# Heads mixed in transposed form in the narrow attention blocks of a decoder megakernel

## The chip, the cores and the metric

The kernel runs on one core of a Trainium2 chip. The metric is the device time of one execution in microseconds. Before the change it took 1531.8 us (median of three runs, 1526.64 to 1531.86). The profiled execution is one of these executions of the kernel before; all times of instructions below come from it.

## The reference

The input is 32 sequences of 64 tokens with 128 features (2048 rows), plus a context of the same shape for cross attention. Four decoder layers follow one another: attention, cross attention and a feed-forward part (local attention with GLU, two mixtures of experts, an FP8 layer), each with a residual sum and a layer norm. The change touches six of the attention blocks, all with 16 heads of 8 features, here called narrow. Cut to what matters, one of them computes:

```python
q, k, v = x @ wq + bq, src @ wk + bk, src @ wv + bv     # src is x or the context; q, k rotated in L0 and L3
sim  = einsum("bhid,bhjd->bhij", heads(q), heads(k)) / sqrt(8) + mask
attn = softmax(sim)                                     # 64 x 64 for each of 16 heads
out  = einsum("bhij,bhjd->bhid", attn, heads(v))        # 64 x 8 for each head
x    = layernorm(x + merge(out) @ wo + bo)              # L3_CROSS has no wo
```

Everything here is float32, except the masks.

## The kernel before

The state (2048 x 128) stays in SBUF as 16 tiles of 128 rows; a tile holds two sequences. Two tiles are worked on side by side, stream 0 and stream 1, each with its own scratch space (`arena`) and its own four PSUM banks (`ps0`, `ps1`). The order of the work is written out by hand for each engine, and semaphores tie the engines together. Fifteen phases run one after another: L0_ATTN, L0_CROSS, F0_ATTN, F0_GLU, F1_ATTN, F1_GLU, L1_ATTN, L1_CROSS, L1_MOE, L2_ATTN, L2_CROSS, L2_MOE, L3_ATTN, L3_CROSS, L3_FP8. Narrow are L0_ATTN, L1_CROSS, L2_ATTN, L2_CROSS, L3_ATTN and L3_CROSS.

In a narrow phase, `piped3` (L332) issues for each turn (one pair of tiles) a `body(tail, middle, front)`: the front pair is turned and projected, the middle pair gets its scores and softmax, the tail pair is mixed, projected and normed. Eight turns make a phase, and phases of one run follow without a drain. On each engine the steps are:

- TensorE (`narrow_tensor`): for each stream the mix of the tail (`mix`, L620), then values, mask and scores of the middle; then the transposes of the front's x, the transposes of the tail's heads (L647), the projections, the transposes of the probabilities (L465) and the output projection with `wo`.
- VectorE (`narrow_vector`): for each stream `normal_heads` of the tail (L775, L777), then row maxima (L442) and subtraction (L444) of the middle; then the front's queries and keys, and the tail's residual sum (L410) with its statistics.
- ScalarE: values copied out of PSUM (L696), exponentials (L452), copies of the turned probabilities (L459) and of the turned heads (L708), the norm (L716).
- GpSimd (POOL): the keys spread over the heads (L538), the residual, and the power for the norm (L383).

The mix of a tile takes the turned probabilities as weights. For a pair of heads j and a sequence b it multiplies a 128x64 block of them with 18 columns: 8 values of the even head, 8 of the odd head, and two columns (`own_half`) which add up the probabilities of each. The rows of the result are queries. VectorE then inverts 16 sums a row and multiplies; TensorE transposes the heads, ScalarE copies them, and `wo` follows. L3_CROSS has no `wo`: its residual sum reads the heads directly.

`by_tile_steps` (L302) orders the other tiled phases in half turns. Where one phase ends and the next begins it issues the last steps of the old one among the first steps of the new one. After a GLU phase (`ahead`, L316) the old phase's last steps come in pairs.

Of the kernel before, what the change touches and what calls it, by code (L numbers as in the profile page):

```python
# [27 lines left out]
ALU = mybir.AluOpType  # L28
# [43 lines left out]
TURNED_BACK = (L0_CROSS,) + tuple(p for p in NARROW if p != L3_CROSS)  # L72
# [10 lines left out]
    "heads_turned": TURNED_BACK, "headsT_ready": WIDE + TURNED_BACK,  # L83
    "y_ready": tuple(p for p in FINISHED if p != L3_CROSS),
# [34 lines left out]
def program(nc, packs, dram, out):  # L119

    with ExitStack() as ctx:
# [74 lines left out]
        own_half = sb("own_half", [P, 2])  # L196
# [105 lines left out]
        def by_tile_steps(eng, parts):  # L302
# [193 lines left out]
        def values8(s):  # L496
            return big(s, 4, 2 * 8 * 18).rearrange("p (x c) -> p x c", x=16)
# [7 lines left out]
        def mixed_heads(s):  # L505
            return bank(s, 1, 0, 8 * 18).rearrange("p (j c) -> p j c", j=8)
# [12 lines left out]
        def narrow_pool(pool):  # L519
            def run(phases):  # L520
# [10 lines left out]
                if phases[0] == L0_ATTN:  # L531
                    pool.wait_ge(tables_ready, 1)
                    blank_values()
                    pool.wait_ge(x_loaded, 16)
# [40 lines left out]
        def narrow_tensor(pe):  # L575
            def run(phases):
# [2454 lines left out]
```

## Time and profile before

| | |
|---|---|
| median of the runs | 1531.8 us |
| the profiled execution, its own time | 1531.8 us |
| its span | 1530.0 us |
| TensorE matmul busy | 1246.4 us, 81% |
| VectorE busy | 1068.6 us, 70% |
| ScalarE busy | 750.6 us, 49% |
| POOL busy | 881.5 us, 58% |
| chain that ended last | PE 41%, DVE 20%, POOL 16%, issue 13%, ACT 6%, DMA 3% |

PE is TensorE, PEld its weight loads, DVE VectorE, ACT ScalarE, POOL GpSimd. L with a number is a line of the kernel; L345 is the helper that issues every plain matmul, so its rows are told apart by their operands. The shares are means over fifteen phases with different limits, so what a change in one phase is worth is read from that phase's turns. A float32 matmul stands as two records in the counts of PE, a float32 transpose as one.

### The profile page before, as it was taken

To read this page: it belongs to the slowest core of one execution; us is meant where nothing else is said; L and a number is where in the kernel's file an instruction comes from. 1 tells how busy PE (TensorE), PEld (TensorE's weight loads), DVE (VectorE), ACT (ScalarE), POOL (GpSimd) and SP (SyncE) were. 2 spreads that over 40 slices of the span, in tenths; PEclk is the share of its full clock that TensorE was granted. 3 is DMA by queue.
4 is the path that set the end of the run, shared out by engine and by line. 5 is a ranking of instruction groups with operands and counts; after the bars stand their busy time and mean duration, and the time that the engine had idled before them with its cause. 6 is when DMAs were issued, how large, how long until landed. Compare 5 with 4: busy or idle time off the path is not lost.

```text
span 1530.0 us, 38481 instructions
## 1 busy us (share of the span) xinstructions
PE 1246.4 (81%) x13889; PEld 864.4 (56%) x13889; DVE 1068.6 (70%) x2494; ACT 750.6 (49%) x1609; POOL 881.5 (58%) x1114
## 2 busy tenths in 40 slices
PE   7988878887879868689997898774999894899771
PEld 5656645556746557456665565672666663566540
DVE  6876858994679957578885575434777744887874
ACT  3554435554545544244554464343566642556555
POOL 3643448993379955456664563574566633466654
PEclk9999979997989989799999998796999977999995
DMA  9400000000000000000000000115000012000000
GB/s 352 132 1 1 0 0 1 0 0 24 0 1 0 0 1 14 6 2 1 0 0 1 1 0 28 32 46 183 1 1 1 1 37 64 1 0 2 0 0 28
DMA packets 32468, 36.81 MB, mean 24 GB/s; under 512 B 4451, under 2 KB 29283, under 8 KB 31626
## 3 DMA queue, kind: packets, MB, share of 16 engines
q1 hardware_dynamic: 30410, 32.14, 6.3%
q0 software_dynamic: 1984, 3.67, 0.9%
q8 instruction: 47, 0.77, 0.2%
q14 instruction: 27, 0.22, 0.0%
HBM read 26.63 MB, written 9.18 MB: 23 GB/s over the span
## 4 chain that ended last, share of the span: by engine, by line
PE 41%; DVE 20%; POOL 16%; issue 13%; ACT 6%; DMA 3%; POOLq 1%; DVEq 0%; SPq 0%; ACTq 0%
PE ps L345 34%; DVE maxima L442 4%; PE ps L465 4%; POOL arena L538 3%; DVE arena L444 3%; POOL inv_norm L919 3%; POOL arena L924 2%; ACT arena L452 2%; PE ps L839 2%; POOL rstd L383 1%; DVE sq_sum L1058 1%; DMA moe_back<-arena 1%; ACT arena L1249 1%; ACT arena L1015 1%; DVE gate L1825 1%
## 5 line engine op out<-in xcount | busy, mean ns | idle before, releaser
L345 PE MATMUL ps<-arena 64*64 64x64 f32 (+5 forms) x7921 | 399.6, 274 | 25.6 <-ACT arena L459 8.5
L345 PEld LDWEIGHTS ps<-arena 64*64 64x64 f32 (+3 forms) x7921 | 266.1, 143 | 157.7 <-issue 131.9
L538 POOL TENSOR_TENSOR arena<-arena,w_const 128x1024 f32<-128x1024 f32 x96 | 182.3, 1901 | 138.3 <-DVE arena L759 65.8
L442 DVE TENSOR_REDUCE maxima<-ps 128x16 f32<-128x1024 f32 (+1 forms) x144 | 159.1, 1105 | 100.1 <-PE ps L345 100.1
L452 ACT ACTIVATE arena<-arena 128x1024 f32<-128x1024 f32 (+1 forms) x144 | 138.5, 962 | 114.3 <-DVE arena L444 114.0
L444 DVE TENSOR_TENSOR arena<-ps,maxima 128x1024 f32<-128x1024 f32 (+1 forms) x144 | 159.3, 1106 | 4.9
L465 PE MATMUL ps<-w_const,arena 128*128 128x128 f32 x1024 | 141.3, 279 | 21.6 <-ACT arena L452 10.9
L383 POOL TENSOR_TENSOR rstd<-var_eps,minus_half 128x1 f32<-128x1 f32 x144 | 80.5, 570 | 123.6 <-DVE var_eps L888 83.3
L919 POOL TENSOR_TENSOR inv_norm<-sq_floor,minus_half 128x16 f32<-128x16 f32 x32 | 121.9, 3810 | 38.6 <-DVE sq_floor L1061 38.3
L459 ACT COPY arena<-ps 128x1024 f32<-128x1024 f32 (+1 forms) x144 | 131.2, 911 | 23.1 <-PE ps L465 22.7
L465 PEld LDWEIGHTS ps<-w_const,arena 128*128 128x128 f32 x1024 | 114.6, 143 | 35.8 <-ACT arena L452 20.8
L345 PE MATMUL ps<-causal,ident 128*128 128x512 bf16 (+1 forms) x305 | 87.5, 408 | 40.3 <-ACT state L1911 20.4
L345 PE MATMUL ps<-w_fa,shT 128*64 128x256 f32 (+1 forms) x384 | 102.9, 493 | 6.3 <-ACT shT L378 3.6
L839 PE MATMUL ps<-w_const,arena 128*128 128x128 f32 x512 | 73.3, 290 | 33.8 <-POOL arena L924 31.8
L839 PEld LDWEIGHTS ps<-w_const,arena 128*128 128x128 f32 x512 | 60.2, 149 | 70.0 <-issue 66.9
L696 ACT COPY arena<-ps 64x128 f32<-64x128 f32 x192 | 50.1, 261 | 98.7 <-PE ps L345 97.5
L900 POOL TENSOR_TENSOR arena<-arena,inv_sum 128x512 f32<-128x512 f32 (+1 forms) x48 | 65.7, 1369 | 35.9 <-DVE inv_sum L879 35.7
L368 PE MATMUL ps<-w_const,xs 128*128 128x128 f32 x192 | 60.5, 318 | 30.9 <-POOL xs L363 26.0
L924 POOL TENSOR_TENSOR arena<-arena 128x1024 f32<-128x1024 f32 x32 | 75.2, 2350 | 2.5 <-DVE arena L871 2.5
L368 PEld LDWEIGHTS ps<-w_const,xs 128*128 128x128 f32 x192 | 27.6, 144 | 84.9 <-POOL xs L363 39.8
L1108 POOL TENSOR_TENSOR arena<-arena 128x1024 f32<-128x1024 f32 x16 | 37.7, 2357 | 60.4 <-DVE arena L871 60.4
L363 POOL COPY xs<-state 128x128 f32 (+1 forms) x144 | 41.8, 291 | 51.0 <-PE ps L345 36.8
(323 smaller groups left out, 2564.4 us busy)
## 6 DMA issues: line engine op xcount, KB each, us to landing
experts<-in_pack_moe SPq DMA_DIRECT2D x2, 4628.0 KB, 21.2
moe_back<-shT SPq DMA_DIRECT2D x4, 1024.0 KB, 19.4
w_fa<-in_pack_fa SPq DMA_DIRECT2D x2, 1024.0 KB, 11.6
moe_in<-state SPq DMA_DIRECT2D x2, 1024.0 KB, 5.3
arena<-moe_back SPq DMA_DIRECT2D x8, 256.0 KB, 5.0
arena<-moe_back SPq DMA_DIRECT2D x4, 512.0 KB, 5.2
w_a<-in_pack_a SPq DMA_DIRECT2D x1, 1856.0 KB, 17.0
w_fg<-in_pack_fg SPq DMA_DIRECT2D x2, 537.0 KB, 12.1
```

The lines of the kernel that those rows point to most:

```text
L345: return nc.tensor.matmul(o, lhsT, rhs, start=start, stop=stop, skip_group_check=True)
L368: nc.tensor.transpose(bank(s, 0, 0, P), xs[s][:, :], ident).then_inc(signal["x_turned"], 1)
L383: nc.gpsimd.tensor_tensor(rstd[s][:, :], var_eps[s][:, :], minus_half[:, 0:1], ALU.pow)\
L442: nc.vector.reduce_max(mx, sc, X_AXIS).then_inc(signal["max_ready"], 1)
L444: nc.vector.tensor_tensor(probs(s)[:, 0:heads * S].rearrange("p (a h k) -> p a h k", a=2, h=half), sc, mx.unsqueeze(3).broadcast_to([P, 2, ...
L452: nc.scalar.activation(probs(s)[:, 0:n], probs(s)[:, 0:n], ACT.Exp, scale=scale)\
L459: nc.scalar.copy(probsT(s)[:, 0:n], pair(s, 2)[:, 0:n]).then_inc(signal["probsT_ready"], 1)
L465: last = nc.tensor.transpose(pair(s, 2)[:, j * P:(j + 1) * P], probs(s)[:, j * P:(j + 1) * P], ident)
L538: nc.gpsimd.tensor_tensor(keys_wide(s).rearrange("p (b h t) -> p b h t", b=SEQS, h=8), key8(s).rearrange("p (b t) -> p b t", b=SEQS).unsqu ...
L839: last = nc.tensor.transpose(pair(s, first)[:, j * P:(j + 1) * P], source[:, j * P:(j + 1) * P], ident)
L919: nc.gpsimd.tensor_tensor(inv_norm[s][:, :], sq_floor[s][:, :], minus_half[:, :], ALU.pow)\
L924: nc.gpsimd.tensor_tensor(roped(s), roped(s), rope_swapped(s), ALU.add)\
```

## The change

The mix now takes the values as weights and the probabilities as the moving operand, so that its result is already transposed: features in rows, queries in columns.

- The values of a head pair lie in a block of 32 columns, 16 for the pair and the rest zero; four blocks fill four groups of 32 result rows, and two matmuls, one for the even pair and one for the odd pair of a group, accumulate into it. 16 matmuls of 32 weight columns and 64 moving columns replace 16 of 64 weight columns and 18 moving columns.
- The sums of the probabilities are made by 8 more matmuls with a constant matrix (`sum_cols`), 128 moving columns each. Each sum thereby stands in 8 rows.
- VectorE inverts 128x128 sums and multiplies into `outT`. The transposes of the heads and ScalarE's copies of them are gone. In L3_CROSS, TensorE transposes `outT` back and the residual sum reads PSUM.
- The blanking of the value space becomes two memsets of 768 columns a run.
- In `by_tile_steps` the pairing after GLU phases is gone.

```diff
             for ph, depth, step in parts + [(None, 0, None)]:
                 back = -(-max(depth, last_depth) // 2)
-                ahead = last_ph in GLU
                 for j in range(back):
                     for n in STREAMS:
-                        if last_step and ahead and j == 0:
-                            for m in STREAMS:
-                                last_step(tiles_at(whole(last_ph, TURNS + n), m))
-                        elif last_step and not ahead:
+                        if last_step:
                             last_step(tiles_at(whole(last_ph, TURNS + j), n))
                         if step:
                             step(tiles_at(whole(ph, j), n))
...
         def values8(s):
-            return big(s, 4, 2 * 8 * 18).rearrange("p (x c) -> p x c", x=16)
+            return big(s, 4, 8 * 96).rearrange("p (x c) -> p x c", x=8)
...
+        def values_of(s, b, j):
+            return values8(s)[:, b * 4 + j // 2, (j % 2) * 32:(j % 2) * 32 + 32]
...
                 def blank_values():
                     for s in STREAMS:
-                        nc.gpsimd.memset(values8(s)[:, :, 0:16], 0.0)
-                        last = nc.gpsimd.tensor_copy(values8(s)[:, :, 16:18],
-                                                     own_half[:, :].unsqueeze(1).broadcast_to([P, 16, 2]))
+                        last = nc.gpsimd.memset(big(s, 4, 8 * 96), 0.0)
...
                 def mix(t, s):
                     t.wait("values_ready", s)
-                    for j in range(8):
-                        for b in range(SEQS):
-                            last = mm(ps[s][b * S:(b + 1) * S, 1, j * 18:(j + 1) * 18],
-                                      probsT(s)[:, j * P + b * S:j * P + (b + 1) * S], values8(s)[:, b * 8 + j, :])
+                    for b in range(SEQS):
+                        for odd in range(2):
+                            for g in range(4):
+                                j = 2 * g + odd
+                                mm(ps[s][32 * g:32 * (g + 1), 1, b * S:(b + 1) * S], values_of(s, b, j),
+                                   probsT(s)[:, j * P + b * S:j * P + (b + 1) * S], start=odd == 0, stop=odd == 1)
+                    for odd in range(2):
+                        for g in range(4):
+                            j = 2 * g + odd
+                            last = mm(ps[s][32 * g:32 * (g + 1), 1, P:2 * P], sum_cols[:, odd, :],
+                                      probsT(s)[:, j * P:(j + 1) * P], start=odd == 0, stop=odd == 1)
                     last.then_inc(signal["mixed"], 1)
...
-                    if tail and has_out(tail.ph):
-                        for s in STREAMS:
-                            tail.wait("heads_normal", s)
-                            nc.tensor.transpose(bank(s, 1, 3 * P, 4 * P), heads_out[s][:, :], ident)\
-                                .then_inc(signal["heads_turned"], 1)
...
-                        if s == 0 and tail and has_out(tail.ph):
+                        if s == 0 and tail:
                             for o in STREAMS:
-                                tail.wait("headsT_ready", o)
-                                mm(bank(o, 1, 2 * P, 3 * P), outT[o][:, 0, :], part(PREFIX[tail.ph], "wo"))\
-                                    .then_inc(signal["y_ready"], 1)
+                                tail.wait("heads_normal", o)
+                                y = bank(o, 1, 2 * P, 3 * P)
+                                if has_out(tail.ph):
+                                    last = mm(y, outT[o][:, 0, :], part(PREFIX[tail.ph], "wo"))
+                                else:
+                                    last = nc.tensor.transpose(y, outT[o][:, 0, :], ident)
+                                last.then_inc(signal["y_ready"], 1)
...
                     t.wait("mixed", s)
-                    inverse = inv_sum[s][:, 0:16].rearrange("p (j o) -> p j o", j=8)
-                    nc.vector.reciprocal(inverse, mixed_heads(s)[:, :, 16:18]).then_inc(signal["sums_inverted"], 1)
+                    nc.vector.reciprocal(heads_out[s][:, :], bank(s, 1, P, 2 * P)).then_inc(signal["sums_inverted"], 1)
                     t.wait("sums_inverted", s)
-                    nc.vector.tensor_tensor(heads_out[s][:, :].rearrange("p (j o d) -> p j o d", j=8, o=2),
-                                            mixed_heads(s)[:, :, 0:16].rearrange("p j (o d) -> p j o d", o=2),
-                                            inverse.unsqueeze(3).broadcast_to([P, 8, 2, HD8]), ALU.mult)\
+                    nc.vector.tensor_tensor(outT[s][:, 0, :], bank(s, 1, 0, P), heads_out[s][:, :], ALU.mult)\
                         .then_inc(signal["heads_normal"], 1)
...
-                    if tail and has_out(tail.ph):
+                    if tail:
                         sum_vector(tail, lambda s: bank(s, 1, 2 * P, 3 * P), state)
-                    elif tail:
-                        sum_vector(tail, lambda s: heads_out[s][:, :], state, ready="heads_normal")
```

VectorE's queue in the body of a narrow phase, before. The digit behind a name is the stream:

```order
L775 RECIPROCAL inv_sum0<-ps0 128x16
L777 TENSOR_TENSOR heads_out0<-ps0,inv_sum0 128x128
L442 TENSOR_REDUCE maxima0<-ps0 128x16
L444 TENSOR_TENSOR arena<-ps0,maxima0 128x1024
L775 RECIPROCAL inv_sum1<-ps1 128x16
L777 TENSOR_TENSOR heads_out1<-ps1,inv_sum1 128x128
L442 TENSOR_REDUCE maxima1<-ps1 128x16
L444 TENSOR_TENSOR arena<-ps1,maxima1 128x1024
```

The same place now:

```order
L769 RECIPROCAL heads_out0<-ps0 128x128
L771 TENSOR_TENSOR outT0<-ps0,heads_out0 128x128
L436 TENSOR_REDUCE maxima0<-ps0 128x16
L438 TENSOR_TENSOR arena<-ps0,maxima0 128x1024
L769 RECIPROCAL heads_out1<-ps1 128x128
L771 TENSOR_TENSOR outT1<-ps1,heads_out1 128x128
L436 TENSOR_REDUCE maxima1<-ps1 128x16
L438 TENSOR_TENSOR arena<-ps1,maxima1 128x1024
```

The order stays; the reciprocal is of 128x128 in place of 128x16, and the product goes to `outT`.

TensorE's queue in the loop of L0_ATTN, the mix of stream 1 and what follows it, before:

```order
L345 MATMUL ps1<-arena 64x18 x16
L262 REGISTER_ALU
L345 MATMUL ps1<-w_a0,xT1 64x64 x4
L345 MATMUL ps1<-causal16,ident16 128x512 x2
L345 MATMUL ps1<-arena 64x512 x4
L262 ISA
L368 MATMUL ps0<-w_const,xs0 128x128
```

The same place now:

```order
L339 MATMUL ps1<-arena 32x64 x16
L339 MATMUL ps1<-arena,sum_cols 32x128 x8
L260 REGISTER_ALU
L339 MATMUL ps1<-w_a0,xT1 64x64 x4
L339 MATMUL ps1<-causal16,ident16 128x512 x2
L339 MATMUL ps1<-arena 64x512 x4
L260 ISA
L362 MATMUL ps0<-w_const,xs0 128x128
```

The mix has eight matmuls more. A shape is that of the result: 32 rows of features in place of 64 rows of queries.

VectorE's queue where F1_GLU ends and L1_ATTN begins, before. `ps,w_fg` are GLU's, `ps,w_const` L1_ATTN's rotations of a tile's queries and keys:

```order
L1487 SCALAR_TENSOR_TENSOR arena<-ps,w_fg,arena 128x128 x2
L1487 SCALAR_TENSOR_TENSOR arena<-ps,w_fg,arena 85x128
L893 TENSOR_SCALAR state<-total,moments,rstd 128x128
L1500 TENSOR_TENSOR total<-gate,ps 128x128
L869 TENSOR_TENSOR arena<-ps,w_const 128x1024
L870 TENSOR_TENSOR arena<-ps,w_const 128x16x32
L871 TENSOR_TENSOR arena<-ps,w_const 128x16x32
L869 TENSOR_TENSOR arena<-ps,w_const 128x1024
L870 TENSOR_TENSOR arena<-ps,w_const 128x16x32
L871 TENSOR_TENSOR arena<-ps,w_const 128x16x32
L884 BN_STATS stats<-total 128x6
```

The same place now, with the GLU steps of the next tile behind the first rotations:

```order
L859 TENSOR_TENSOR arena<-ps,w_const 128x1024
L860 TENSOR_TENSOR arena<-ps,w_const 128x16x32
L861 TENSOR_TENSOR arena<-ps,w_const 128x16x32
L874 BN_STATS stats<-total 128x6
L876 BN_AGGR moments<-stats 128x2
L878 TENSOR_SCALAR var_eps<-moments 128x1
L1477 SCALAR_TENSOR_TENSOR arena<-ps,w_fg,arena 128x128 x2
L1477 SCALAR_TENSOR_TENSOR arena<-ps,w_fg,arena 85x128
L883 TENSOR_SCALAR state<-total,moments,rstd 128x128
L1490 TENSOR_TENSOR total<-gate,ps 128x128
L859 TENSOR_TENSOR arena<-ps,w_const 128x1024
L860 TENSOR_TENSOR arena<-ps,w_const 128x16x32
```

Before, two GLU tiles' multiplications stood ahead of the first rotation; now one of them stands behind it, and GLU's very last one stands behind the rotations of the second tile.

## Rows read from the trace of the kernel before

**Rows 1.** Chain of waits, L1_CROSS, one turn: start us, us, what

```profile
883.72 5.83 PE ps L345 x100
...
889.57 1.24 DVE maxima L442
...
893.20 1.09 PE ps L465 x8
894.29 5.83 PE ps L345 x100
```

**Rows 2.** Timeline, same turn: start us, us, engine, line, operation, tiles, shape, count [idle before]

```profile
883.65 1.11 PE L345 MATMUL ps<-arena 128*64 128x18 f32 x32
...
884.60 0.45 PE L345 MATMUL ps<-w_fa,cs 128*64 128x64 f32 x8
...
889.08 0.25 DVE L775 RECIPROCAL inv_sum<-ps 128x16 f32<-128x16 f32 x1
...
889.36 0.29 DVE L777 TENSOR_TENSOR heads_out<-ps,inv_sum 128x128 f32<-128x128 f32 x1
...
890.46 0.38 PE L647 MATMUL ps<-w_const,heads_out 128*128 128x128 f32 x2
```

**Rows 3.** One line's instructions: ns minimum/median/maximum, first and last start us, forms

```profile
L1825 DVE RECIPROCAL gate<-gate x16: 952/953/955, 130.0 to 205.8; 128x128 f32<-128x128 f32 x16
...
L526 POOL MEMSET arena<- x8: 310/313/316, 3.4 to 1293.8; 128x256 f32 x8
```

**Rows 4.** Timeline of TensorE in F0_ATTN, matmuls on 64x64 tiles

```profile
249.56 0.69 PE L345 MATMUL ps<-arena 64*64 64x64 f32 x32
250.19 0.39 PE L345 MATMUL ps<-causal,ident 128*128 128x256 bf16 x2
```

**Rows 5.** Chain of waits, L2_CROSS, one turn

```profile
1183.62 2.40 PE ps L345 x48
...
1188.44 0.26 DVE inv_sum L775
...
1193.64 2.40 PE ps L345 x48
```

**Rows 6.** Timeline, L3_ATTN, one turn

```profile
1341.99 0.46 PE L345 MATMUL ps<-w_fa,xT 128*64 128x64 f32 x8 [0.53 <-POOL arena L538]
...
1342.89 0.25 DVE L775 RECIPROCAL inv_sum<-ps 128x16 f32<-128x16 f32 x1
...
1344.07 1.23 DVE L442 TENSOR_REDUCE maxima<-ps 128x16 f32<-128x1024 f32 x1 [0.61 <-PE ps L345]
...
1349.09 1.11 PE L345 MATMUL ps<-arena 128*64 128x18 f32 x32
...
1350.09 0.32 PEld L345 LDWEIGHTS ps<-w_fa,xT 128*64 128x64 f32 x8
...
1353.68 0.46 PE L345 MATMUL ps<-w_fa,xT 128*64 128x64 f32 x8 [0.53 <-POOL arena L538]
```

**Rows 7.** Chain of waits, L3_CROSS, one turn

```profile
1440.55 5.88 PE ps L345 x100
...
1449.26 2.14 DVE total L410 x2
...
1452.01 5.88 PE ps L345 x100
```

**Rows 8.** Timeline of TensorE: into F1_ATTN (first row), into L1_ATTN (others)

```profile
419.68 0.91 PE L345 MATMUL ps<-w_fg,arena 128*128 128x128 f32 x6 [3.44 <-DVE arena L1487]
...
628.40 0.27 PE L368 MATMUL ps<-w_const,xs 128*128 128x128 f32 x1
...
642.60 1.62 PE L345 MATMUL ps<-w_fg,arena 128*128 128x128 f32 x6 [4.96 <-DVE arena L1487]
...
646.43 0.45 PE L368 MATMUL ps<-w_const,xs 128*128 128x128 f32 x1 [2.21 <-POOL xs L363]
...
657.46 0.33 PE L368 MATMUL ps<-w_const,xs 128*128 128x128 f32 x1
```

More of the change, by code:

```diff
@@ L71 @@
 KEPT = (F0_ATTN, F0_GLU, F1_ATTN)
-TURNED_BACK = (L0_CROSS,) + tuple(p for p in NARROW if p != L3_CROSS)
 FIRES = {
@@ L82 @@
     "mixed": ATTN + (L0_CROSS,), "sums_inverted": ATTN + (L0_CROSS,), "heads_normal": ATTN + (L0_CROSS,),
-    "heads_turned": TURNED_BACK, "headsT_ready": WIDE + TURNED_BACK,
-    "y_ready": tuple(p for p in FINISHED if p != L3_CROSS),
+    "heads_turned": (L0_CROSS,), "headsT_ready": WIDE + (L0_CROSS,), "y_ready": FINISHED,
     "resid_ready": NARROW + GLU + (L0_CROSS,), "ln_bias": NARROW + (L0_CROSS, L1_ATTN), "sums_ready": WIDE + (L0_CROSS,), "gate_exp": (L0_CROSS,), "gate_den": (L0_CROSS,), "gate_ready": (L0_CROSS,),
@@ L195, in program @@
         inv_norm = [sb(f"inv_norm{s}", [P, 16]) for s in STREAMS]
-        own_half = sb("own_half", [P, 2])
+        sum_cols = sb("sum_cols", [P, 2, 32])
         heads_out = [sb(f"heads_out{s}", [P, D]) for s in STREAMS]
@@ L503, in y_bias @@
             return big(0, 3)[:, k * D:(k + 1) * D]
-        def mixed_heads(s):
-            return bank(s, 1, 0, 8 * 18).rearrange("p (j c) -> p j c", j=8)
+        def values_of(s, b, j):
+            return values8(s)[:, b * 4 + j // 2, (j % 2) * 32:(j % 2) * 32 + 32]
         def narrow_runs(phases):
@@ L525, in blank_values @@
                     for s in STREAMS:
-                        nc.gpsimd.memset(values8(s)[:, :, 0:16], 0.0)
-                        last = nc.gpsimd.tensor_copy(values8(s)[:, :, 16:18],
-                                                     own_half[:, :].unsqueeze(1).broadcast_to([P, 16, 2]))
+                        last = nc.gpsimd.memset(big(s, 4, 8 * 96), 0.0)
                     last.then_inc(values_blank, 1)
                 if phases[0] == L0_ATTN:
+                    blank_values()
+                if phases[0] == L0_ATTN:
+                    pool.wait_ge(x_loaded, 16)
                     pool.wait_ge(tables_ready, 1)
-                    blank_values()
-                    pool.wait_ge(x_loaded, 16)
                 def spread_keys(t, s):
@@ L696, in body @@
                                 last = nc.scalar.copy(
-                                    values8(s)[rows, :, par * HD8:(par + 1) * HD8],
-                                    ps[s][rows, 0, 0:P].rearrange("p (x d) -> p x d", x=16))
+                                    values8(s)[rows, :, :].rearrange("p x (o c) -> p x o c", o=2)
+                                    [:, :, :, par * HD8:(par + 1) * HD8],
+                                    ps[s][rows, 0, 0:P].rearrange("p (x o d) -> p x o d", x=8, o=2))
                             last.then_inc(signal["values_ready"], 1)
@@ L704, in body @@
                             turn_x_act(front, s, False)
-                    if tail and has_out(tail.ph):
-                        for s in STREAMS:
-                            tail.wait("heads_turned", s)
-                            nc.scalar.copy(outT[s][:, 0, :], bank(s, 1, 3 * P, 4 * P))\
-                                .then_inc(signal["headsT_ready"], 1)
                     if middle:
@@ L789, in body @@
                         queries_and_keys(front, 0)
-                    if tail and has_out(tail.ph):
+                    if tail:
                         sum_vector(tail, lambda s: bank(s, 1, 2 * P, 3 * P), state)
-                    elif tail:
-                        sum_vector(tail, lambda s: heads_out[s][:, :], state, ready="heads_normal")
                     if front:
@@ L2835, in _ @@
                 nc.vector.memset(shT[s][:, :], 0.0)
+            nc.vector.memset(sum_cols[:, :, :].rearrange("p o c -> p (o c)"), 0.0).then_inc(setup_done, 1)
+            dve.wait_ge(setup_done, 2)
             for par in range(2):
-                for half in range(2):
-                    last = nc.vector.memset(own_half[half * S:(half + 1) * S, par:par + 1], float(par == half))
-            last.then_inc(setup_done, 1)
+                for odd in range(2):
+                    first = odd * 16 + par * HD8
+                    nc.vector.memset(sum_cols[par * S:(par + 1) * S, odd, first:first + HD8], 1.0)
             dve.wait_ge(loaded["const"], 16)
```

## The prediction

> **What bounds the kernel now.** I read the chain of waits first, then the time-ordered list of one turn in each attention block. A narrow block works in turns: two tiles (stream 0 and stream 1), one pass of the loop body. In L1_CROSS the chain repeats every 10.57 us [rows 1]: 5.83 us of TensorE (mix, values, mask and scores of both streams), then on VectorE the row maxima and the subtraction of stream 1, the exponential, eight transposes of probabilities in 1.09, and again TensorE from 894.29. So here the two mixes stand on the path, and VectorE stands right beside it: its reciprocal of stream 1 starts at 889.08, its multiply at 889.36 [rows 2], and the maxima follow at 889.57, the very moment when the scores are ready. In L2_CROSS (no mask matmuls) the reciprocal itself is in the chain, at 1188.44, and a turn is 10.02 [rows 5]. In L3_ATTN, which rotates, TensorE's values of stream 1 wait for POOL's spread keys at 1341.99 and again at 1353.68, a turn of 11.69; the reciprocal of stream 1 starts 1.18 us before the maxima behind it, with 0.61 idle between [rows 6]. In L3_CROSS a turn is 11.46 (1440.55 to 1452.01), and VectorE's sum is in its chain with 2.14 [rows 7].
>
> The chain and the lists show how often each occurs: L1_CROSS 7 turns of 10.57 with both a mix and a new softmax, L2_ATTN 7 of 10.57, L2_CROSS 8 of 10.02, one more of that kind at the start of L3_CROSS: 23. L0_ATTN and L3_ATTN have about 15 of 11.7. L3_CROSS has 6 of 11.46.
>
> **The reciprocal (VectorE).** Before, it inverts 128x16 sums in 0.25 us [rows 2]; now it inverts 128x128. That shape is in the trace on another line: 953 ns, sixteen times, 952 to 955 [rows 3]. The step from 16 to 128 elements is 6.2 ns each, far above that of a copy. The source is PSUM in one row and SBUF in the other; bounds therefore 0.29 (it runs like the multiply, [rows 2]) and 0.95, and I take 0.95, since it is the same operation on the same shape. The multiply keeps its shape and its 0.29. So each tile has 0.70 us more on VectorE, 96 tiles.
> - L1_CROSS and both L2 blocks: stream 1's reciprocal begins when the subtraction of stream 0 is done. The chain then runs scores of stream 0, maxima, subtraction, reciprocal, multiply, maxima of stream 1: 0.70 longer per turn. Stream 0's is covered: it starts 1.1 us after the mix and has the gap until its scores come.
> - L0_ATTN, L3_ATTN: reciprocal 0.95 and about 0.23 until the next instruction may start make 1.18 to 1.2, against 1.18 for stream 1 [rows 6]; stream 0 has a little more. Just hidden: 0, at most +0.1 a turn.
>
> **The mix (TensorE).** Each float32 matmul has two records. Before, 16 matmuls (128x64 weights, 18 columns) stand as 32 records, from 883.65 to the next step at 884.60: 0.95 us, that is 16 pairs of 0.059, two column halves at once [rows 2]. Now there are 16 matmuls with 32-column weights and 64 moving columns, and 8 with 128 moving columns for the sums, on four groups of 32 columns. No row shows 32-column tiles. The nearest one: 64x64 tiles, four at once, 64 moving columns, 32 records from 249.56 to 250.19, 0.63 [rows 4]; eight rounds of 0.059 are 0.47, and 0.16 remains for the change of tile shape. A 128-column float32 pass costs 0.11 (eight transposes in 1.09 with a tail of about 0.2, [rows 1]). With four at once: 8 x 0.059 + 4 x 0.11 = 0.91, and 0.13 for a change of shape that mix-to-values did not have: 1.04, so +0.09. Two at once: 0.94 + 0.88 + 0.13 = 1.95, +1.00. One at a time would be 3.8. I take 1.04, since streams of different tiles already overlap without loss in both rows.
>
> The Trainium skill, TensorEngine Tiling (Array Packing), section Key Properties, says that a change of tiling mode drains the engine; by that rule the extra change costs something, and the 0.16 left over in [rows 4] agrees. TensorE: Matmul & The Clock Gate (the Trainium skill), section Measured speedup vs the span model, has three 32-column tiles at 2.38 times one after the other, not three; scaled to four (an estimate from that page), a mix would be about 0.23 longer than mine and the whole 5 us longer. No run here shows it.
>
> **Head transposes and their copies.** Two transposes a turn (0.38 on TensorE, [rows 2]) and two ScalarE copies go. In L1_CROSS and L2 they lie in time that waits for the softmax of stream 1, so they give nothing; nor do they where the chain is POOL's. There they cover the longer mix instead: mix to values was 1.00 (1349.09 to 1350.09, [rows 6]), the values wait for the spread keys at that very time, and TensorE now arrives 0.22 earlier, so 1.04 + 0.1 fits. At the end of a run of blocks, copy and transpose stood in the chain, about as long as one longer reciprocal: 0.
>
> **L3_CROSS.** Its sum read two SBUF operands and took 2.14 for two tiles with POOL at work; now it reads TensorE's transpose in PSUM like the other blocks. The turn falls back to the L1_CROSS chain, 10.57, plus 0.70 and 0.09: 11.36 against 11.46, -0.1 a turn. What is late next is the same VectorE chain. Its very end gets a transpose: +1.2.
>
> **Blanking.** Per run, POOL's two memsets of 256 columns at 0.31 [rows 3] and two copies become two memsets of 768 columns: 0.31 to 0.93 each, beside the projection. 0.3 in all, between 0 and 2.5.
>
> **Order after the GLU phases.** Twice a GLU phase drains into an attention phase. Before, the last GLU steps ran in pairs ahead of the new phase's; now they alternate. That lets tile 0 of the new phase start earlier and puts its work ahead of GLU's tiles 14 and 15 in every queue. Into F1_ATTN the old order made TensorE idle 3.44 us before the last down-projection (419.68); into L1_ATTN tile 0's transpose is at 628.40, the last down-projection at 642.60 after 4.96 idle, tile 1's transpose at 646.43, 18.0 us later [rows 8]. In the new order tile 1 need not wait for the last GLU tile, but tile 2 does, behind tile 1's rotation. I follow it tile by tile with the same durations and find L1_ATTN's third tile some 2 us earlier, F1_ATTN's POOL chain 1 us later. Bounds: -7 (18.0 less the 11.0 to tile 2's transpose at 657.46) to +3, and -3.4 to +4. Taken: -1 for both.
>
> **Sum.** 23 x (0.70 + 0.09) = 18.2; L3_CROSS 6 x -0.10 = -0.6, its end +1.2; L0/L3_ATTN 0; blanking +0.3; order -1. Together +18.1. The profiled execution took 1531.8 (span 1530.0), which is also the median of the runs. 1531.8 + 18 = 1549.9; I say 1549.5.
>
> **Rivals.**
> - A, the 32-column tiles do not overlap four wide but two wide. For it: no row shows such tiles. Against: 64-column and 64x64 tiles do. Each mix +1.00: 23 turns with both mixes on TensorE's chain +2.0 = 46; 15 rotating turns +0.7 = 11; L3_CROSS 12.57 against 11.46, 6 turns = 7. 1531.8 + 64 + 1 = 1597.
> - B, faster: the reciprocal from PSUM is short, and L3_CROSS's gain decides. Place: VectorE between the two softmaxes. At 0.29 a tile: 23 x (0.04 + 0.09) = 3.0; L3_CROSS 6 x (10.70 - 11.46) = -4.6; the rest +0.5, and the order at its better end -8: about 1523. The sign turns at about 0.08 extra, a reciprocal of 0.33. Against: 953 ns sixteen times without spread.
> - C, no change: the reciprocal costs what I say, but the alternating order gives back all it could, 7 + 3.4, plus a turn or two hidden: about 1538 or just under. For it: the 18.0 us stop. Against: the GLU tail has to run in any order, and behind more work.
>
> **How the numbers follow.** My case 0.70, A 0.12, B 0.08, C 0.10. Half a per cent is 7.7 us, about what a measurement can tell here. My case and A are slower, C is the same, B faster: 0.82, 0.10, 0.08. My case alone spans 1541 to 1560 (partial overlap of tiles is in it); the range reaches down to C and up for a mix half way: 1536 to 1568. A and B lie outside, 0.20.
>
> **What would show it.** Right: a reciprocal of 128x128 near 950 ns; turns of L1_CROSS and L2_ATTN near 11.36, L2_CROSS 10.8, L3_CROSS near 11.4 with sums of 0.29, L3_ATTN still 11.7; mix to values near 1.04; TensorE's waits in these blocks on VectorE. Wrong: a mix of 1.9 (A), a reciprocal under 0.33 (B), tile 1 of L1_ATTN less than 12 us after tile 0 and everything later 8 us or more ahead (C), or a granted clock in the cross blocks clearly below that of before, since TensorE's gaps grow by 0.7 us a turn; L3_CROSS with turns of 11.46 is my reason to expect none.

## The result, and the profile after

The changed kernel takes 1570.1 us (median of 4 runs, 1568.8 to 1571.3), the kernel before 1531.8 (4 runs, 1526.6 to 1532.3). The ratio is 1.0257, interval 1.0233 to 1.0282: slower by 38 us. The forecast was 1549.5, slower by 18, with a range up to 1568. The sign was right and the size was not.

The profiled execution of the changed kernel has a span of 1568.0 us at a granted clock of 0.914; before it was 1530.0 at 0.921.

The chain of waits of the changed kernel, one turn of L1_CROSS (start us, us, what), against [rows 1]:

```profile
893.32 1.24 DVE maxima L436
...
895.72 0.96 DVE heads_out L769
...
896.91 1.23 DVE maxima L436
898.15 1.24 DVE arena L438
899.41 1.07 ACT arena L446
900.52 1.09 PE ps L459 x8
901.62 3.01 PE ps L339 x66
904.65 1.24 DVE maxima L436
```

The repeat is 904.65 - 893.32 = 11.33 us, against 10.57. The chain now goes from stream 0's scores through VectorE to stream 1's maxima, with the reciprocal in it. The new instructions themselves, from the timeline of the same turn and from the list of one line (ns minimum/median/maximum, first and last start us, forms):

```profile
901.54 0.65 PE L339 MATMUL ps<-arena 128*32 128x64 f32 x32
902.02 0.62 PE L339 MATMUL ps<-arena,sum_cols 128*32 128x128 f32 x16
902.57 0.32 PEld L339 LDWEIGHTS ps<-w_fa,cs 128*64 128x64 f32 x8 [0.20 <-issue]
...
L769 DVE RECIPROCAL heads_out<-ps x96: 945/949/960, 26.1 to 1524.7; 128x128 f32<-128x128 f32 x96
...
L404 DVE TENSOR_TENSOR total<-arena,ps x96: 277/280/290, 35.5 to 1526.4; 128x128 f32<-128x128 f32 x96
```

The reciprocal takes 0.95 from PSUM as it does from SBUF [rows 3]. The mix runs from 901.54 to 902.57, 1.03 us, and no L3_CROSS sum takes 2.0 us any more.

To see where 38 us went, I lined up the two traces by the 144 exponentials of the attention blocks, which both kernels have in the same order. The table gives how far the changed kernel is behind at the end of each stretch, worked out from the starts of those exponentials.

| stretch | behind at its end, us | added in it |
|---|---|---|
| L0_ATTN, its end, L0_CROSS, F0_ATTN | 3.1 | 3.1 |
| F0_GLU and the first two tiles of F1_ATTN | 7.4 | 4.3 |
| rest of F1_ATTN | 8.4 | 1.0 |
| F1_GLU up to the first exponential of L1_ATTN | 7.5 | -0.9 |
| from L1_ATTN's first exponential to its second | 16.7 | 9.2 |
| rest of L1_ATTN | 16.4 | -0.4 |
| L1_CROSS (7 turns) | 21.7 | 5.3 |
| L1_MOE and the start of L2_ATTN | 24.0 | 2.3 |
| L2_ATTN, L2_CROSS (15 turns) | 35.6 | 11.6 |
| L2_MOE | 33.9 | -1.7 |
| L3_ATTN | 34.8 | 0.9 |
| L3_CROSS | 35.7 | 0.9 |
| the end | 38.0 | 2.3 |

The attention turns cost what was forecast. The two places behind the GLU phases cost 12.6 up to the second exponential of each block, where the forecast had -1. TensorE's timeline of the changed kernel into F1_ATTN (first two rows) and into L1_ATTN, against [rows 8]; the bracket is the idle time ahead and what ended it:

```profile
420.89 1.05 PE L339 MATMUL ps<-w_fg,arena 128*128 128x128 f32 x6 [2.11 <-DVE arena L1477]
...
432.47 1.62 PE L339 MATMUL ps<-w_fg,arena 128*128 128x128 f32 x6 [5.80 <-DVE arena L1477]
...
633.43 0.27 PE L362 MATMUL ps<-w_const,xs 128*128 128x128 f32 x1
...
646.76 0.38 PE L362 MATMUL ps<-w_const,xs 128*128 128x128 f32 x1
...
663.35 1.62 PE L339 MATMUL ps<-w_fg,arena 128*128 128x128 f32 x6 [5.75 <-DVE arena L1477]
664.76 0.42 PE L362 MATMUL ps<-w_const,xs 128*128 128x128 f32 x1
...
666.12 1.92 PE L829 MATMUL ps<-w_const,arena 128*128 128x128 f32 x8
667.83 3.30 PE L339 MATMUL ps<-w_a,xT 128*128 128x512 f32 x4
...
682.75 0.45 PE L362 MATMUL ps<-w_const,xs 128*128 128x128 f32 x1 [5.87 <-POOL xs L357]
```

The four x transposes (L362) start at 633.43, 646.76, 664.76 and 682.75: the steps are 13.3, 18.0 and 18.0 us. Before they were 18.0, 11.0 and 10.4 (the fourth started at 667.90), so a stop of one tile became a stop of three. VectorE's and GpSimd's timelines tell what stands in the way:

```profile
659.26 1.21 DVE L436 TENSOR_REDUCE maxima<-ps 128x16 f32<-128x1024 f32 x1
660.51 1.23 DVE L438 TENSOR_TENSOR arena<-ps,maxima 128x1024 f32<-128x1024 f32 x1
...
662.34 0.86 DVE L1477 SCALAR_TENSOR_TENSOR arena<-ps,w_fg,arena 128x128 f32<-128x128 f32 x3
...
665.08 0.29 DVE L1490 TENSOR_TENSOR total<-gate,ps 128x128 f32<-128x128 f32 x1 [1.62 <-PE ps L339]
...
679.84 1.23 DVE L438 TENSOR_TENSOR arena<-ps,maxima 128x1024 f32<-128x1024 f32 x1
680.98 0.28 DVE L874 BATCH_NORM_STATS2 stats<-total 128x6 f32<-128x128 f32 x1
...
681.82 0.55 POOL L377 TENSOR_TENSOR rstd<-var_eps,minus_half 128x1 f32<-128x1 f32 x1 [5.70 <-DVE var_eps L878]
682.32 0.29 POOL L357 COPY xs<-state 128x128 f32<-128x128 f32 x1
```

GLU's last tile pays twice. On VectorE its multiplications (L1477, 662.34) stand behind L1_ATTN's rotations, maxima and subtraction, and TensorE's next x transpose stands behind its down-projection. Then its sum is ready at 665.08, but its statistics (L874) are issued one step later, at 680.98, again behind an attention tile's rotations and softmax. GpSimd's copy for tile 3 (L357, 682.32) stands behind the inverse root of those statistics (L377). Both waits of TensorE are over 5 us.

### The profile page after: what moved, and what is told of

Read it like the earlier page. It is cut to its first block, busy times and chain, and to the rows that moved or that the text cites. A ratio compares the mean times of both kernels' runs of the same rounds, so it can differ in the third digit from the quotient of the medians.

```text
span 1568.0 us, 41351 instructions
## 1 busy us (share of the span) xinstructions
PE 1256.6 (80%) x15361; PEld 853.4 (54%) x15361; DVE 1120.7 (71%) x2495; ACT 734.9 (47%) x1529; POOL 883.2 (56%) x1106
## 4 chain that ended last, share of the span: by engine, by line
PE 38%; DVE 24%; POOL 14%; issue 13%; ACT 7%; DMA 2%; POOLq 1%; DVEq 0%; SPq 0%; ACTq 0%
PE ps L339 31%; DVE maxima L436 6%; PE ps L459 4%; DVE arena L438 4%; POOL inv_norm L909 3%; ACT arena L446 3%; DVE heads_out L769 3%; POOL arena L914 2%; POOL arena L531 2%; PE ps L829 2%; DVE sq_sum L1048 1%; ACT arena L1005 1%; ACT arena L1239 1%; DVE gate L1815 1%; POOL rstd L377 1%
## 5 line engine op out<-in xcount | busy, mean ns | idle before, releaser
L339 PE MATMUL ps<-arena 64*64 64x64 f32 (+5 forms) x7921 | 359.8, 281 | 23.8 <-ACT arena L453 8.3
L339 PEld LDWEIGHTS ps<-arena 64*64 64x64 f32 (+4 forms) x7921 | 218.9, 134 | 156.8 <-issue 125.6
L377 POOL TENSOR_TENSOR rstd<-var_eps,minus_half 128x1 f32<-128x1 f32 x144 | 80.3, 569 | 131.3 <-DVE var_eps L878 88.9
L769 DVE RECIPROCAL heads_out<-ps 128x128 f32<-128x128 f32 x96 | 91.4, 953 | 55.1 <-PE ps L339 54.8
L362 PE MATMUL ps<-w_const,xs 128*128 128x128 f32 x192 | 61.1, 321 | 34.5 <-POOL xs L357 29.6
L890 POOL TENSOR_TENSOR arena<-arena,inv_sum 128x512 f32<-128x512 f32 (+1 forms) x48 | 65.7, 1369 | 34.8 <-DVE inv_sum L869 34.6
L362 PEld LDWEIGHTS ps<-w_const,xs 128*128 128x128 f32 x192 | 27.8, 145 | 88.3 <-issue 45.8
## 6 DMA issues: line engine op xcount, KB each, us to landing
w_fa<-in_pack_fa SPq DMA_DIRECT2D x2, 1024.0 KB, 11.6
w_fg<-in_pack_fg SPq DMA_DIRECT2D x2, 537.0 KB, 12.4
```

The source lines that it names most:

```text
L339: return nc.tensor.matmul(o, lhsT, rhs, start=start, stop=stop, skip_group_check=True)
L377: nc.gpsimd.tensor_tensor(rstd[s][:, :], var_eps[s][:, :], minus_half[:, 0:1], ALU.pow)\
L769: nc.vector.reciprocal(heads_out[s][:, :], bank(s, 1, P, 2 * P)).then_inc(signal["sums_inverted"], 1)
```

## The experiments

Times are medians; the ratio is to the kernel before, run on the same chip beside each, with a 95% interval. The changed kernel, experiments 1 to 4, experiments 5 to 8 and experiment 9 ran on different chips or at different times, so across them the ratios compare better than the medians. Where not said otherwise the diff is against the changed kernel; those of experiments 3, 4 and 5 are against the kernel of experiment 1.

**1. The order put back.**

```diff
+                ahead = last_ph in GLU
...
-                        if last_step:
+                        if last_step and ahead and j == 0:
+                            for m in STREAMS:
+                                last_step(tiles_at(whole(last_ph, TURNS + n), m))
+                        elif last_step and not ahead:
```

> The changed kernel with one thing put back: after a GLU phase the last four GLU steps again run in pairs ahead of the attention phase's first two. Theory O (the alternating order itself costs what the trace shows at the two places: first exponential of F1_ATTN 3.6 us later and its second another 0.7, the first two of L1_ATTN 9.2 us further apart, less 0.85 gained on the first): 12.6 us come back, about 1557.5, and the second exponential of L1_ATTN comes 12.4 us after the first, not 21.6. Rival P (these delays come from the wide blocks' share of the tiles or of the clock, which the new form of the narrow attention disturbs): nothing comes back, about 1570.

Measured: 1551.3 us, ratio 1.0142 (1.0108 to 1.0176), 18.8 less than the changed kernel (17.6 by the ratios). The second exponential of L1_ATTN comes 12.4 us after the first. TensorE waits 4.93 us before GLU's last down-projection, as in the kernel before (4.96), and no longer before tile 3's transpose. Theory O holds, and P falls. What is left over before is 20 to 23 us (20.0 between the two traces, 21.7 by the ratio, 22.8 between the medians), where the forecast had 19 for all its other terms together.

**2. The new order alone, in the kernel before.** The reverse of the diff of experiment 1, on the kernel before.

> The kernel before with the alternating order alone. Theory O: 1531.8 + 12.6 = 1544.4, with the second exponential of L1_ATTN 21.6 us after the first. Rival P: 1531.8. My forecast's own step said -1 (1531).

Measured: 1546.0, ratio 1.0108 (1.0072 to 1.0144), against 1528.5 for before beside it: 17.5 us from the order alone (16.5 by the ratio), with 21.6 us between the two exponentials. Experiments 1 and 2 agree on 16 to 19 us, each good to about 6. In the traces, from F0_ATTN's last exponential to the second of L1_ATTN, the order costs 13.7 (1) and 16.9 (2). The rest of experiment 1's difference is in the MoE phases and the starts behind them. Their length moved from run to run without any edit there (L1_MOE and its surroundings 127.1 to 131.7 us, L2_MOE 82.4 to 87.6), so I don't say that it belongs to the order. The stretch into F1_ATTN moved too: from F0_ATTN's last exponential to the second of F1_ATTN it took 86.3 to 87.8 us in the kernels with the old order, 90.5 in the changed kernel and 92.6 in experiment 2. Its share of the price, 4.3 in the table, is thus known to some 2 us only.

**3. A short reciprocal**, with the old order. Sixteen sum columns are inverted and used for all 128, so the output is another one.

```diff
-                    nc.vector.reciprocal(heads_out[s][:, :], bank(s, 1, P, 2 * P)).then_inc(signal["sums_inverted"], 1)
+                    nc.vector.reciprocal(heads_out[s][:, 0:16], bank(s, 1, P, P + 16)).then_inc(signal["sums_inverted"], 1)
...
-                    nc.vector.tensor_tensor(outT[s][:, 0, :], bank(s, 1, 0, P), heads_out[s][:, :], ALU.mult)\
+                    nc.vector.tensor_tensor(outT[s][:, 0, :].rearrange("p (a c) -> p a c", c=16),
+                                            bank(s, 1, 0, P).rearrange("p (a c) -> p a c", c=16),
+                                            heads_out[s][:, 0:16].unsqueeze(1).broadcast_to([P, 8, 16]), ALU.mult)\
```

> The changed kernel with the old order, and with the reciprocal taken of the first 16 query columns only (0.25 us, as before); the multiply keeps its shape and uses those 16 for all 128, so the output is not the reference's. Theory R (the 0.70 us of the longer reciprocal are paid once a turn where VectorE is in the chain, hidden where POOL is): 23 turns of narrow attention and 6 of L3_CROSS 0.70 shorter, 20.3, and about 0.7 at each of four ends of a run: near 1557.5 - 22 = 1535. Turns of L1_CROSS 10.65, of L3_CROSS 10.65. Rival M (the TensorE side, mix with 24 matmuls, is what keeps the turn up): a turn shrinks by less than 0.3, over 1549.

Measured: 1528.2 against 1551.3, 23.1 less; ratio to before 0.9989 (0.9971 to 1.0007). The group line of this kernel's reciprocal (count | busy us, mean ns | idle before):

```profile
L773 DVE RECIPROCAL heads_out<-ps 128x16 f32<-128x16 f32 x96 | 24.1, 252 | 45.2 <-PE ps L343 44.9
```

A turn of L1_CROSS is 10.72 (exponential to exponential), 0.61 under the changed kernel's and 0.15 above the 10.57 of before. The reciprocal is out of its chain of waits, which goes back to TensorE:

```profile
896.77 5.98 PE ps L343 x132
...
907.49 5.98 PE ps L343 x132
```

These 5.98 were 5.83 before [rows 1]: the two mixes of a turn, each 0.08 longer, are the 0.15. Theory R holds, with 23 for 22; M falls. With the short reciprocal the form comes out level with the kernel before, although it has L3_CROSS's sum from PSUM, which alone gives 7 us (experiment 6). So the longer mixes and the ends of the runs cost about what that gives, and the reciprocal's 23 us come on top.

**4. Take the reciprocal out of the chain.** Old order; on VectorE stream 1's reciprocal and multiply go behind its softmax, and on TensorE the output products go last.

```diff
-                        if tail:
+                        if tail and s == 0:
                             normal_heads(tail, s)
                         if middle:
                             softmax_vector(middle, H8, streams=(s,))
+                    if tail:
+                        normal_heads(tail, 1)
...
-                        if s == 0 and tail:
+                        if s == 1 and tail:
```

> The changed kernel with the old order, and on VectorE stream 1's reciprocal and multiply moved behind stream 1's maxima and subtraction; on TensorE the output products move behind the probability transposes of stream 1. Theory C (the chain of a turn runs through VectorE ahead of the second maxima, and only there): 0.95 + 0.29 leave the chain, a turn of L1_CROSS falls from 11.33 to about 10.1, L2_CROSS to 9.6, L3_CROSS to 10.1, 30 turns x 1.25 = 37 less than with the old order alone, about 1520. Rival D (the sum, the norm and the copy of the result, which wait for the later products, come into the chain in place): 10.8 or more a turn, 1540 or more.

Measured: 1591.2, ratio 1.0410 (1.0375 to 1.0445), 40 us slower than with the old order alone. A turn of L1_CROSS is 12.37. Theory C falls; the time and the turn are as rival D had them, and the timeline shows where the wait is, further on than I had it:

```profile
910.22 0.61 PE L343 MATMUL ps<-w_fa,outT 128*128 128x128 f32 x4
...
910.80 0.55 DVE L408 TENSOR_TENSOR total<-arena,ps 128x128 f32<-128x128 f32 x2 [1.14 <-PE ps L343]
...
911.96 0.65 PE L343 MATMUL ps<-arena 128*32 128x64 f32 x32 [1.14 <-ACT arena L457]
```

TensorE ends its turn with a wait for the sum (`res_sum`), because the sum reads the bank that the next mix writes. Products last means sum last, and the mix starts 1.14 us after TensorE's last product. The changed kernel has next to nothing there (its transposes end at 900.52 + 1.09 = 901.61, its mix stands in the chain from 901.62). The bracket in the last row names a copy of ScalarE instead (L457, 910.41 to 911.43). That one is stream 1's, and the first mix doesn't need it: in the changed kernel stream 0's mix starts at 901.54, before stream 1's copy begins at 901.65. The two sums end at 911.35; what the last 0.6 us before 911.96 are, the trace doesn't show. That TensorE waits for the sum is thus read from the code and from the order in time. Experiment 5, with the products in their old place, takes 25 us back.

**5. The same on VectorE alone**, TensorE's queue left as it is.

> The changed kernel with the old order, and on VectorE stream 1's reciprocal and multiply behind stream 1's maxima and subtraction; TensorE's queue as it is, output products ahead of the probability transposes of stream 1. Theory D (the end of the turn is TensorE's: with the products behind the transposes it had to wait for VectorE's sum before the next mix): here the sum comes before the transposes end, the products hold these up by about 0.5, and a turn of L1_CROSS is about 10.9 against 11.33 and 12.38, in all 1551.3 - 29 x 0.4 = 1540. Rival F (VectorE itself is full): 11.3 or more a turn, 1551 or more.

Measured: 1566.1, ratio 1.0233 (1.0198 to 1.0269). A turn is 11.54 in L1_CROSS, where I had 10.9, and 12.88 in L3_ATTN, where it was 11.70. Its chain of waits:

```profile
903.52 0.96 DVE heads_out L773
...
904.50 0.30 DVE outT L775
...
904.84 0.94 PE ps L343 x6
905.78 0.87 PE ps L463 x8
906.65 5.98 PE ps L343 x132
```

The multiply (904.50) comes late, and behind it on TensorE stand stream 1's output product and its two projections (three matmuls, six records, 0.94) ahead of the transposes of probabilities. TensorE sits idle for 0.97 us before that product. The reciprocal left one chain and entered another. D's numbers are missed and F's are met, but not for F's reason: VectorE is busy for 37.4 of 46.2 us over four turns (81%), so it isn't full; it is late at one place.

L3_ATTN, which the reciprocal had not touched until then, loses 1.2 a turn on VectorE itself. There the moved pair stands ahead of the front's rotation (L750), on whose result GpSimd's spread of the keys waits:

```profile
1368.74 1.22 DVE L442 TENSOR_TENSOR arena<-ps,maxima 128x1024 f32<-128x1024 f32 x1
...
1369.88 0.94 DVE L773 RECIPROCAL heads_out<-ps 128x128 f32<-128x128 f32 x1
...
1371.07 1.12 DVE L750 SCALAR_TENSOR_TENSOR arena<-ps,w_fa,w_const 128x128 f32<-128x128 f32 x4
```

From the subtraction to the rotation are 2.33 us. In experiment 1 they were 1.14 (1362.00 to 1363.14). Moving the wait for the sum further back was not tried on the chip: the next mix would write a bank that the sum may still be reading.

**6. L3_CROSS's sum from PSUM, in the kernel before.**

```diff
-    "y_ready": tuple(p for p in FINISHED if p != L3_CROSS),
+    "y_ready": FINISHED,
...
-                        if s == 0 and tail and has_out(tail.ph):
+                        if s == 0 and tail:
                             for o in STREAMS:
+                                if not has_out(tail.ph):
+                                    tail.wait("heads_normal", o)
+                                    mm(bank(o, 1, 2 * P, 3 * P), ident, heads_out[o][:, :])\
+                                        .then_inc(signal["y_ready"], 1)
+                                    continue
...
-                    if tail and has_out(tail.ph):
+                    if tail:
                         sum_vector(tail, lambda s: bank(s, 1, 2 * P, 3 * P), state)
-                    elif tail:
-                        sum_vector(tail, lambda s: heads_out[s][:, :], state, ready="heads_normal")
```

> The kernel before with one thing from the change: in L3_CROSS the sum reads PSUM. Its heads, which lie with queries in the partitions there, get into PSUM by one product with the identity as weights. Theory S (L3_CROSS gains by the sum's operand alone): turns of L3_CROSS 10.57 instead of 11.46, 6 x 0.89 = 5.3 less, about 0.5 more at its end: about 5 less than before. Rival T (the gain there belongs to the transposed form): no gain or a loss from the added product.

Measured: 1523.8, ratio 0.9951 (0.9934 to 0.9968): 7 us faster than before. In the trace the stretch of L3_CROSS is 5.3 us shorter, as theory S had it; the rest lies in stretches that the edit doesn't touch. Turns of L3_CROSS are 10.57, six times, and the sum's row in this kernel, against the one of before under it:

```profile
L410 DVE TENSOR_TENSOR total<-arena,ps x96: 275/286/291, 36.1 to 1479.7; 128x128 f32<-128x128 f32 x96
```
```profile
L410 DVE TENSOR_TENSOR total<-arena,heads_out x16: 280/282/2018, 1414.7 to 1488.4; 128x128 f32<-128x128 f32 x16
```

The long sums are six of the sixteen, the second one of a turn each time, 2.02 us. Each starts just after GpSimd's spread of the keys (L538), lies beside it for 1.87 us and ends 0.15 after it. In this kernel both sums of those turns lie wholly beside L538 too and take 0.29. Theory S holds. What the change gained in L3_CROSS does not need the transposed form, and this version beats both kernels.

**7. A third order, in the kernel before.** All GLU steps that are left first, then the attention phase's.

```diff
-                        if last_step and ahead and j == 0:
-                            for m in STREAMS:
-                                last_step(tiles_at(whole(last_ph, TURNS + n), m))
+                        if last_step and ahead and j == 0 and n == 0:
+                            for k in STREAMS:
+                                for m in STREAMS:
+                                    last_step(tiles_at(whole(last_ph, TURNS + k), m))
```

> The kernel before with a third order after the GLU phases: all the GLU steps that are left first, and then the attention phase's. Theory Q (what costs is a GLU tile queued behind attention steps on VectorE and GpSimd): without any such tile this is not worse than the old order by more than 4 us, 1526 to 1536, and far from the 1546 of the alternating one. Rival U (it is the overlap that counts, the more alternation the better, and the new order loses for another reason): 1540 or more, since nothing overlaps.

Measured: 1533.7, ratio 1.0009 (0.9989 to 1.0029), against 1.0108 in experiment 2. Draining the GLU phase first costs nothing that can be told from 0 (4.4 us at the interval's upper end); alternating costs about 17. Theory Q holds, U falls.

**8. TensorE kept busy, new order.** In the changed kernel 30 and 80 small products of constants ahead of the down-projections of GLU's tiles 14 and 15, and 80 ahead of tile 3's x transpose. The expectation speaks of L1_ATTN only; the edit of the down-projections stands in code that both GLU phases use, so it also filled the waits into F1_ATTN.

```diff
+                    if isinstance(t.v, int) and t.v == 2 and s == 1:
+                        for _ in range(80):
+                            mm(bank(s, 0, 0, P), ident16[:, :], causal16[:, :].unsqueeze(1).broadcast_to([P, 2, S]))
                     turn_x_pe(t, s)
...
+                    if isinstance(t.v, int) and t.v == 14:
+                        for _ in range(80 if s else 30):
+                            mm(bank(s, 3, 0, P), ident16[:, :], causal16[:, :].unsqueeze(1).broadcast_to([P, 2, S]))
                     t.wait("gated_ready", s)
```

> The changed kernel, alternating order kept; TensorE fills the three waits into L1_ATTN (before the down-projections of GLU's tiles 14 and 15, and before the transpose of tile 3) with 30, 80 and 80 small products of constants, so that it does not go idle. Theory K (of the 9.2 us lost there about 4 are TensorE at half clock behind the waits: 8 transposes 1.92 for 1.04, wide products 3.30 for 1.88, transposes of probabilities 1.97 for 1.09): the second exponential of L1_ATTN comes 17 to 18 us after the first, and the kernel takes about 1566. Rival W (the waits alone are the loss, the clock is hidden beside VectorE and GpSimd): 21 us or more, 1570.

Measured: 1559.1, ratio 1.0170 (1.0137 to 1.0203), 11 less than the changed kernel (13 by the ratios). TensorE's timeline of this kernel, into L1_ATTN:

```profile
653.83 4.64 PE L339 MATMUL ps<-causal,ident 128*128 128x128 bf16 x80
659.55 0.94 PE L339 MATMUL ps<-w_fg,arena 128*128 128x128 f32 x6 [1.09 <-DVE arena L1483]
...
661.28 1.04 PE L829 MATMUL ps<-w_const,arena 128*128 128x128 f32 x8
662.15 1.88 PE L339 MATMUL ps<-w_a,xT 128*128 128x512 f32 x4
```

The same three groups took 1.62, 1.92 and 3.30 behind an idle wait. From F0_ATTN's last exponential to the second of F1_ATTN this kernel takes 4.3 us less than the changed one, from F1_ATTN's last to the second of L1_ATTN 2.9 less (20.4 instead of 21.6 between the first two, which is not the 17 to 18 of theory K; the first comes 1.6 earlier too). The granted clock, from the table of stretches (columns: window, us, busy time of each engine, PEclk, DMA share, GB/s), for a stretch of 40 us that holds the passage into F1_ATTN: before (aligned 3 us earlier), changed, filled:

```profile
405.00:445.00 40.00, 27.37 (x167) 17.06 (x169) 23.18 (x47) 16.33 (x36) 20.78 (x17) 0.87 0.00 0
```
```profile
408.00:448.00 40.00, 27.49 (x151) 16.42 (x149) 19.61 (x44) 14.06 (x33) 16.60 (x14) 0.74 0.00 0
```
```profile
409.00:449.00 40.00, 31.28 (x282) 22.75 (x282) 25.20 (x51) 16.55 (x36) 21.96 (x17) 0.97 0.00 1
```

So neither K's numbers (17 to 18, 1566) nor W's 1570 came out, but K holds in kind. Of the 12.6 us that the changed kernel lost in these two stretches, 7.2 came back with TensorE at its upper level (2.4 GHz) for more of the time. I estimate from this that about half of the loss, or a little more, is TensorE at its lower level (1.2 GHz) behind the longer waits, and the rest the waits themselves. The 4.3 of F1_ATTN in it is uncertain by some 2 us (experiment 2).

**9. Both finds in the kernel before**: experiment 6, and 70 small products in the 4.96 us wait of [rows 8]. As in experiment 8, the edit also fills the wait at the same place into F1_ATTN.

> The kernel before with L3_CROSS's sum reading PSUM (5 to 7 us faster by itself) and with TensorE filling the one wait of 4.96 us ahead of GLU's last down-projection into L1_ATTN with 70 small products of constants. Theory K (a wait leaves TensorE at half clock, and what it runs next is in the chain): the first and second exponential of L1_ATTN 2 to 3 us earlier, about 0.994 x before - 3 = 1519. Rival W (hidden beside GpSimd and VectorE): no more than 0.3 us, 1522.

Measured: 1523.7, ratio 0.9923 (0.9896 to 0.9950). The interval overlaps that of experiment 6 (0.9934 to 0.9968), so the times don't tell K from W; the trace does. From F1_ATTN's last exponential to the second of L1_ATTN the kernel takes 109.6 us, before 109.9, where K had 2 to 3 less. The timeline says why:

```profile
638.75 5.29 PE L345 MATMUL ps<-causal,ident 128*128 128x128 bf16 x70
643.88 0.89 PE L345 MATMUL ps<-w_fg,arena 128*128 128x128 f32 x6
646.98 0.30 PE L368 MATMUL ps<-w_const,xs 128*128 128x128 f32 x1 [2.21 <-POOL xs L363]
...
648.08 1.83 PE L842 MATMUL ps<-w_const,arena 128*128 128x128 f32 x8
649.70 2.81 PE L345 MATMUL ps<-w_a,xT 128*128 128x512 f32 x4
```

The down-projection gets its 0.89 for 1.62, but behind it another wait of 2.21 remains, and the eight transposes take 1.83 again (1.91 before). Rival W holds here.

## Why the prediction was wrong, point by point

- **Reciprocal, 0.95 and +0.70 a turn in 23 turns.** Right: 0.949, and experiment 3 takes 23.1 us out. That is these turns (23 x 0.70 = 16.1), the six of L3_CROSS (4.2) and the ends of the runs. Turns of L1_CROSS 11.33 (11.36 forecast), L2_CROSS 10.79 (10.8), L3_ATTN 11.72 (11.7).
- **Mix, four tiles at once, mix to values 1.04.** Right: 1.03. Rival A, two at once (1.95), does not occur. The Trainium skill (TensorE: Matmul & The Clock Gate, Measured speedup vs the span model) has three such tiles at 2.38 times one. By the estimate from that page a mix would have taken 0.23 more, 1.27; here it took 1.03, and the measurement decides. By TensorEngine Tiling (Array Packing) of the Trainium skill, Key Properties, a change of tiling mode drains the engine. The 0.20 idle ahead of the weights at 902.57 agrees, though no run takes it apart.
- **L3_CROSS, -0.10 a turn.** Right: -0.13, 11.33 for 11.46, all sums at 0.28, and by experiment 6 it is the operand.
- **Clock in the cross blocks.** It stayed: 1.00 and 0.99 over L2's turns, 1.00 and 1.00 over L3_CROSS.
- **Ends of a run of blocks.** Too small: forecast 0 and +1.2, measured about +1.5 at L0_ATTN's end (from the last transposes of probabilities to the last sum 5.60 for 4.11) and +2.3 at the kernel's. I had set the vanished copy and transpose against one longer reciprocal. Not in the sum were the longer mixes with nothing beside them (3.56 for 2.23 at L0_ATTN's end, with TensorE at half its rate from the fifth group of matmuls on) and, at the very end, two reciprocals in a row instead of one.
- **Order after the GLU phases, -1, bounds -7 to +3 and -3.4 to +4.** This step failed, and with it the forecast. It measured +8.3 (-0.9 and +9.2) into L1_ATTN, far above its upper bound, and +4.3 into F1_ATTN, at its upper bound; over the whole kernel experiments 1 and 2 price it at 16 to 19 us. The lower bounds came from rows, but the upper ones, +3 and +4, stood in the forecast without a reason. Three things in the step were wrong. I followed GLU's last tile only to its down-projection; its statistics, one step later, stop GpSimd's copy for tile 3 a second time (5.87 us). I put the attention tile's rotation ahead of it, but not the maxima and the subtraction (2.4 us, twice). And I used "the same durations": behind each wait TensorE ran at half its rate, 1.92 for 1.04, 3.30 for 1.88, which experiment 8 prices at 4.3 + 2.9 us. (Tile 1's transposes ran at that rate before as well, in 1.91; what is new is that it happens once more.)

Experiment 1 closes the sum: with the order put back the kernel takes 1551.3, by its ratio 1548 to 1559, where the forecast without its order step had 1550.5. What stays open is the 4 to 5 us of experiment 1's 18.8 that lie in the MoE phases and the starts behind them, where the length varies from run to run by as much.

Rival C had the right place with the wrong sign; the check it named (tile 1 of L1_ATTN less than 12 us behind tile 0) came out at 13.3, and I had no check for tiles 2 and 3, where the time went.

## What to carry to other kernels

When two software-pipelined phases are interleaved by step, follow the last tile of the old phase through every lag it has, the statistics and the norm too, on each engine's in-order queue; alternating it with the new phase's long steps was worse here, by about 17 us, than either draining it first or running it ahead. Bounds for such a step must also be worked out with TensorE's durations at the lower clock behind each wait that is longer than those of the trace. And a gain that comes with a large rewrite may need only one operand moved: find it and try it alone.

## What the runs showed of the hardware that I had not expected

- A 128x128 VectorE sum of two SBUF operands took up to 2.02 us while GpSimd spread the keys (L538), the same sum with one operand in PSUM 0.28 to 0.29 in all 96 instances, beside L538 too (experiment 6).
- Four 32-column tiles of float32 matmuls ran as one, which was forecast but which no row before had shown: groups of four started every 0.056 us with 64 moving columns and 0.11 with 128.
- What filling a wait with products gave did not outlast the next wait. The next eight transposes went from 1.92 to 1.04 in experiment 8, where 1.09 us of waiting was left, but only from 1.91 to 1.83 in experiment 9, with a wait of 2.21 behind the filled one. Behind experiment 8's third filled wait, followed by waits of 1.21 and 1.57, they took 1.89.
